# Attention over a sequence: layer 3 by quarters of the batch, scores transposed on VectorE

**Profiler page.** The page is one execution under the profiler, slowest core; times in us unless marked ns, Lnnn a source line. Parts: engine busy times, 40 slices in busy tenths (PEclk is TensorE's granted clock), DMA queues, the critical chain, the costliest instruction groups (busy, mean ns, idle before and its releaser), DMA issues.

```text
span 281.3 us, 5786 instructions
## 1 busy us (share of the span) xinstructions
PE 261.9 (93%) x2230; PEld 85.5 (30%) x2230; DVE 224.7 (80%) x317; ACT 157.4 (56%) x267; POOL 204.2 (73%) x142
## 2 busy tenths in 40 slices
PE   7994999999999979999989979999999999799884
PEld 5541223322322222233223213223223222222152
DVE  2779799698897967996896776996979869666785
ACT  2531565774675555567637717557655755657611
POOL 8750000199699599898797797996997996998560
PEclk9999799999999999999999979999999999999999
DMA  6998999999799899998999899999999898980401
GB/s 108 168 187 166 157 150 236 225 153 279 159 151 240 220 150 298 192 162 299 161 150 328 128 161 323 157 177 299 154 204 270 141 276 185 286 363 1 132 19 21
DMA packets 212515, 53.71 MB, mean 191 GB/s; under 512 B 205144, under 2 KB 205704, under 8 KB 212488
## 3 DMA queue, kind: packets, MB, share of 16 engines
q1 hardware_dynamic: 208112, 52.31, 84.8%
q10 hardware_dynamic: 3800, 0.48, 1.1%
q0 software_dynamic: 576, 0.56, 0.9%
HBM read 53.20 MB, written 0.13 MB: 190 GB/s over the span
## 4 chain that ended last, share of the span: by engine, by line
SPq 56%; PE 21%; DMA 7%; DVE 6%; issue 5%; POOL 3%; ACT 1%; DVEq 0%; POOLq 0%; ACTq 0%
SPq L243 51%; PE pA L454 7%; DMA squares<-in_L_rec_sequence_emb 6%; SPq L265 5%; PE pB L464 4%; PE pL L487 3%; PE pL L480 3%; PE pB L501 2%; DVE X L685 2%; DVE HidA L822 1%; DMA b_sb<-in_L_rec_b 1%; PE pL L529 1%; DVE X L692 1%; POOL squares L238 1%; ACT G L325 1%
## 5 line engine op out<-in xcount | busy, mean ns | idle before, releaser
L662 POOL TENSOR_TENSOR mix<-mix 128x520 f32<-128x520 f32 (+5 forms) x48 | 95.6, 1992 | 4.5
L316 ACT ACTIVATE HidA<-HidA,VA 128x512 f32<-128x512 f32 x100 | 67.0, 724 | 39.6 <-DVE HidA L822 39.6
L651 POOL TENSOR_TENSOR mix<-seq_sb,E 128x4096 f32<-128x4096 f32 (+2 forms) x12 | 76.2, 6351 | 5.2 <-ACT E L348 4.8
L325 ACT ACTIVATE G<-pL,bias 128x512 f32<-128x512 f32 x100 | 60.6, 688 | 30.2 <-PE pL L487 30.2
L685 DVE STREAM_TRANSPOSE X<-squares 128x1024 f32<-128x1024 f32 x50 | 61.8, 1236 | 12.7 <-DMA squares<-in_L_rec_sequence_emb 12.7
L692 DVE SCALAR_TENSOR_TENSOR X<-pT,P_pair,X 128x512 f32<-128x512 f32 x100 | 69.7, 737 | 0.2
L454 PE MATMUL pA<-X,w_seq 64*64 64x512 f32 x400 | 54.0, 609 | 9.9 <-DVE HidA L822 9.5
L822 DVE TENSOR_TENSOR HidA<-pA,UA 128x1024 f32<-128x1024 f32 x50 | 59.7, 1194 | 3.9 <-PE pA L454 3.7
L454 PE MATMUL pA<-X,w_sb 64*64 64x512 f32 x400 | 53.5, 603 | 0.0
L480 PE MATMUL pL<-HidA,w2A 64*64 64x512 f32 x400 | 47.6, 591 | 1.8 <-DVE bias L732 1.8
L464 PE MATMUL pB<-X,wB 128*32 128x512 f32 x400 | 48.2, 600 | 0.0
(11 more groups left out here) (130 smaller groups left out, 139.5 us busy)
## 6 DMA issues: line engine op xcount, KB each, us to landing
seq_sb<-in_L_rec_sequence_emb SPq DMA_DIRECT2D x12, 2048.0 KB, 10.3
squares<-in_L_rec_sequence_emb SPq DMA_DIRECT2D x92, 256.0 KB, 5.1
squares<-in_L_rec_sequence_emb SPq DMA_DIRECT2D x9, 128.0 KB, 3.7
seq_sb<-in_L_rec_sequence_emb SPq DMA_DIRECT2D x1, 1024.0 KB, 5.0
squares<-in_L_rec_sequence_emb POOLq DMA_DIRECT2D x4, 128.0 KB, 5.5
mask_i<-in_r_mask SPq DMA_DIRECT2D x1, 400.0 KB, 5.1
squares<-in_L_rec_sequence_emb ACTq DMA_DIRECT2D x3, 128.0 KB, 4.6
tgt_sb<-in_L_rec_target_emb SPq DMA_DIRECT2D x1, 128.0 KB, 2.3
```

The source lines that it names most:

```text
L316: last = nc.scalar.activation(h, h, ACT.Tanh, scale=0.5, bias=VA[:, 4 * u + i:4 * u + i + 1])
L325: nc.scalar.activation(G[p % NG][:, :], pL2[p % 4][:, :], ACT.Tanh, scale=0.5, bias=bias2[:, 0:1])\
L651: nc.gpsimd.tensor_tensor(mix[:, 0:k, 0:n, 0:D], seq_sb[c % RING][:, 0:k, 0:n, :], e[:, 0:k, 1:n + 1].unsqueeze(3).to_broadcast([P, k, n, ...
L662: nc.gpsimd.tensor_tensor(mix[:, 0:k, 0:n, :], mix[:, 0:k, 0:n, :], mix[:, 0:k, n:2 * n, :], ALU.add)\
```

**Starting point.**

- time, median of 2 runs: 281.02 us (280.05 to 281.99)
- profiled execution: 283.14 us, span 281.3 us, granted clock 0.988
- busy: PE 261.9 us (93%), DVE 224.7 (80%), POOL 204.2 (73%), ACT 157.4 (56%)
- DMA queue q1: 208112 packets, 52.31 MB, 84.8% of 16 engines
- layer 3, L501: 176 records of 128x512, busy 21.6 us, mean 609 ns
- row copy, L332: 11 x 687 ns on ScalarE (full blocks)
- quad transposition, L685: 50 x 1,236 ns on VectorE, 128x1,024
- chain that ended last: SyncE's queue (squares, L243) 51%, PE 21%, DMA 7%, DVE 6%

**Reference program.**

```python
B, S, D = (512, 200, 64); POS_DIM = 2; H1, H2 = (80, 40); NEG_INF = -1000000000.0
tgt = jnp.broadcast_to(target_emb[:, None, :], (B, S, D))
pos = jnp.broadcast_to(pos_emb[None, :, :], (B, S, POS_DIM))
tgt = jnp.concatenate([tgt, pos], axis=-1) @ proj_w + proj_b
din = jnp.concatenate([tgt, sequence_emb, tgt - sequence_emb, tgt * sequence_emb], axis=-1)
h = jax.nn.sigmoid(din @ w1 + b1)
h = jax.nn.sigmoid(h @ w2 + b2)
score = (h @ w3 + b3)[..., 0]
score = jnp.where(mask == 0, jnp.float32(NEG_INF), score)
attn = jax.nn.softmax(score, axis=-1)
return jnp.einsum('bs,bsd->bd', attn, sequence_emb)
```

**Patch.** Layer 3 now makes one matmul of 128 columns per pair and batch quarter: strip `j` of the tile takes the columns of `G` that belong to quarter `j` of every 32 samples' group, read with a step of 32 elements, and accumulates all 8 pairs, so that each strip holds 16 steps in its rows. The tile is then 128x128 and lies in a bank of layer 2 (`pL2[0]`), behind layer 1's last units in the order. VectorE transposes it within its 32x32 squares, PSUM to PSUM, as the first of now five softmax steps. The row copy on ScalarE and the transposition on TensorE are gone; the last bias, which the row copy added, is taken from the preset value of masked scores instead, so the preset is a tensor_scalar in place of a memset. The buffers `rows` become `crossed_sb`.

```diff
     NT = P // TILE
-    PPT = BLK // 2 // NT
+    PPT = BLK // 2
...
-        rows = [sb(f"rows{r}", [P, 512]) for r in range(2)]
+        crossed_sb = [sb(f"crossed_sb{r}", [P, Q * D]) for r in range(2)]
...
 
         def bank3(c):
-            return {NBLK - 2: pA[:, 512:1024], NBLK - 1: pL2[0]}.get(c, pB)
-
-        def bank_st(c):
-            return {NBLK - 2: pA[:, 512:1024], NBLK - 1: pL2[1]}.get(c, pL2[0])
+            return pA[:, 512:1024] if c == NBLK - 2 else pL2[0]
...
-        SOFT, PART, LAST = 4, 6, 4
+        SOFT, PART, LAST = 5, 6, 4
...
-            def copy_rows(c):
-                act.wait_ge(s_l3, c + 1)
-                if c >= 2:
-                    act.wait_ge(s_st, c - 1)
-                nc.scalar.activation(rows[c % 2][:, :].rearrange("p (r k) -> p r k", k=SQ),
-                                     bank3(c)[:, :].rearrange("p (k r) -> p r k", r=TILE), ACT.Identity,
-                                     bias=bias3[:, 0:1]).then_inc(s_rows, 1)
-
             def exponentials(c):
-                act.wait_ge(s_soft, SOFT * c + 3)
+                act.wait_ge(s_soft, SOFT * c + 4)
...
                     first_units(2 * n)
-                c = block_of_last_group(n - L3_LAG)
-                if c is not None and c < NBLK - 2:
-                    copy_rows(c)
                 if 0 <= g < NGRP:
                     for j in range(4):
                         second_layer(4 * g + j)
                 if n < NGRP:
                     first_units(2 * n + 1)
-            copy_rows(NBLK - 2)
-            copy_rows(NBLK - 1)
             exponentials(NBLK - 2)
...
-            def layer3(c, groups):
+            def layer3(c):
+
+                if c == NBLK - 2:
+                    pe.wait_ge(s_za, NQ)
                 if c < NBLK - 2:
-                    pe.wait_ge(s_zb, groups)
+                    pe.wait_ge(s_g, last_pair(c) + 2)
                 else:
-                    pe.wait_ge(s_za, NQ)
-                pe.wait_ge(s_g, last_pair(c) + 1)
-                per = pairs_of(c) // NT
-                for k in range(per):
+                    pe.wait_ge(s_g, last_pair(c) + 1)
+                for k in range(pairs_of(c)):
+                    p = c * BLK // 2 + k
+                    columns = G[p % NG][:, :].rearrange("p (l m j h) -> p j m h l", l=SQ, m=Q, j=NT)
                     for j in range(NT):
-                        p = c * BLK // 2 + j * per + k
-                        last = nc.tensor.matmul(bank3(c)[j * TILE:(j + 1) * TILE, :], w3s[:, k, :], G[p % NG][:, :],
-                                                start=(k == 0), stop=(k == per - 1))
+                        last = nc.tensor.matmul(bank3(c)[j * TILE:(j + 1) * TILE, 0:P].rearrange("p (m h l) -> p m h l", m=Q, h=2),
+                                                w3s[:, k, :], columns[:, j, :, :, :], start=(k == 0),
+                                                stop=(k == pairs_of(c) - 1))
                 last.then_inc(s_l3, 1)
-
-            def transpose_scores(c):
-                pe.wait_ge(s_rows, c + 1)
-                for q in range(Q):
-                    last = nc.tensor.transpose(bank_st(c)[:, q * P:(q + 1) * P], rows[c % 2][:, q * P:(q + 1) * P],
-                                               ident[:, :])
-                last.then_inc(s_st, 1)
...
-                c = block_of_last_group(n - L3_LAG)
-                if c is not None and n < NGRP:
-                    layer3(c, n)
                 if 0 <= g < NGRP and n != NGRP - 1:
                     layer2_last(g)
                 if n < NGRP:
-                    if c is not None:
-                        pe.wait_ge(s_rows, c + 1)
                     layer1_last(n)
-                    if c is not None:
-                        pe.wait_ge(s_g, 4 * g + 1)
-                        transpose_scores(c)
-            layer3(NBLK - 2, NGRP)
-            layer3(NBLK - 1, NGRP)
-            transpose_scores(NBLK - 2)
-            transpose_scores(NBLK - 1)
+                c = block_of_last_group(n - L3_LAG)
+                if c is not None and n < NGRP:
+                    layer3(c)
+            layer3(NBLK - 2)
+            layer3(NBLK - 1)
...
+            def preset(r):
+
+                nc.gpsimd.tensor_scalar(masked[r][:, :, 1:BLK + 1], bias3[:, :].unsqueeze(2).to_broadcast([P, Q, BLK]),
+                                        NEG_INF, None, ALU.add).then_inc(s_fill, 1)
+
+            pool.wait_ge(s_vset, BIAS_SET)
             for r in range(2):
-                nc.gpsimd.memset(masked[r][:, :, 1:BLK + 1], NEG_INF).then_inc(s_fill, 1)
+                preset(r)
             nc.gpsimd.memset(acc[:, :, :], 0.0).then_inc(s_tree, 1)
...
                 if c + 2 < NBLK:
-                    nc.gpsimd.memset(masked[c % 2][:, :, 1:BLK + 1], NEG_INF).then_inc(s_fill, 1)
+                    preset(c % 2)
...
-                nc.vector.tensor_tensor(bias3[:, :], pL2[1][:, 8:9], b3_sb[:, :], ALU.add).then_inc(s_vset, 1)
+                nc.vector.tensor_scalar(bias3[:, :], pL2[1][:, 8:9], b3_sb[:, 0:1], -1.0, ALU.add, ALU.mult)\
+                  .then_inc(s_vset, 1)
...
             def softmax_step(c):
 
                 n = steps_of(c)
-                x = n // NT
-                scores = bank_st(c)[:, :].rearrange("p (q j x) -> p q j x", q=Q, j=NT)[:, :, :, 0:x]
-                new_max = bank_st(c)[:, :].rearrange("p (q x) -> p q x", q=Q)[:, :, TILE - 1:TILE]
-                dve.wait_ge(s_st, c + 1)
+                scores = bank3(c)[:, P:2 * P].rearrange("p (q x) -> p q x", q=Q)
+                new_max = scores[:, :, TILE - 1:TILE]
+                dve.wait_ge(s_l3, c + 1)
+                nc.vector.transpose(bank3(c)[:, P:2 * P], bank3(c)[:, 0:P]).then_inc(s_soft, 1)
+                dve.wait_ge(s_soft, SOFT * c + 1)
                 dve.wait_ge(s_fill, c + 1)
                 if c == 0:
                     dve.wait_ge(s_mask, 16)
-                nc.vector.copy_predicated(
-                    masked[c % 2][:, :, 1:n + 1].rearrange("p q (j x) -> p q j x", j=NT),
-                    mask_i[:, :, c * BLK:c * BLK + n].rearrange("p q (j x) -> p q j x", j=NT),
-                    scores).then_inc(s_soft, 1)
-                dve.wait_ge(s_soft, SOFT * c + 1)
+                nc.vector.copy_predicated(masked[c % 2][:, :, 1:n + 1], mask_i[:, :, c * BLK:c * BLK + n],
+                                          scores[:, :, 0:n]).then_inc(s_soft, 1)
+                dve.wait_ge(s_soft, SOFT * c + 2)
                 nc.vector.tensor_reduce(new_max, masked[c % 2][:, :, 0:n + 1], AX.X, ALU.max).then_inc(s_soft, 1)
-                dve.wait_ge(s_soft, SOFT * c + 2)
+                dve.wait_ge(s_soft, SOFT * c + 3)
                 if c >= 2:
                     dve.wait_ge(s_exp, c - 1)
                 nc.vector.tensor_tensor(shifted[c % 2][:, :, 0:n + 1], masked[c % 2][:, :, 0:n + 1],
```

More of the change, by code:

```diff
@@ L183, in din_attention_program @@
         s_l3 = sem("layer3_done")
-        s_rows = sem("rows_copied")
-        s_st = sem("scores_transposed")
         s_fill = sem("scores_preset")
@@ L375, in _ @@
                 act.wait_ge(s_crossed, c - SHARED)
-                nc.scalar.activation(rows[c % 2][:, 0:k * D], crossed[c][:, 0:k * D], ACT.Copy).then_inc(s_back, 1)
+                nc.scalar.activation(crossed_sb[c % 2][:, 0:k * D], crossed[c][:, 0:k * D], ACT.Copy).then_inc(s_back, 1)
         @block.tensor
@@ L541, in bring_back @@
                     there = slice((1 - h) * HALF, (2 - h) * HALF)
-                    last = nc.tensor.matmul(sums[c][there, 0:k * D], ident[half, half], rows[c % 2][half, 0:k * D],
+                    last = nc.tensor.matmul(sums[c][there, 0:k * D], ident[half, half], crossed_sb[c % 2][half, 0:k * D],
                                             start=False, stop=True)
```

**After the run.** Run time went up by 3.3%.

The kernel after takes 289.94 us (median of 11 runs, 287.4 to 291.15) against 280.39 us for the kernel before on the same chips (10 runs): the ratio is 1.033, 95% interval 1.0284 to 1.0377. The change made it 3.3% slower. The profiled execution has a span of 288.4 us at a granted clock of 0.994.

The account below looks back on a forecast made before the run. The prediction took TensorE and the DMA engines both to bound the loop. From 281.0 us it took 1.0 for eleven blocks and 1.5 for the tail, giving 278.5, then added half a microsecond for GpSimd: 279.0 us, range 275.5 to 288.

Parts of the forecast that it names:

- matmuls of 128 columns keep pace: Layer 3 in the loop: 64 short matmuls stay at 1.92 us a call plus about 0.2 us for weight loads.
- the way to the other side: Layer 3's moving operand, step 32, read at half speed: about 3.9 us a call, 295 us; slower by over 2%: 0.20.
- The transfers bound the loop as much as TensorE: In the loop both bound the kernel, DMA share 0.93 and 0.96; near saturation, transfers allow about 1 us over eleven blocks.
- A stall of 0.2 to 0.3 us per block from the longer VectorE chain: In the loop, layer 3, softmax, quad transposition and targets get as long as TensorE's next two stages: 0.2 to 0.3 us.
- The wait for ScalarE's row copy: Per block in the loop, TensorE loses this wait besides the 0.66 us score transposition; no separate size given.
- VectorE's transposition itself: VectorE's added transposition in the softmax chain, priced at about 0.2 us.
- The gain of 1.5 us in the tail: At the end, VectorE's 2.02 us idle for the last block but one's scores shrinks; 1.5 us gained after its 0.25 us transposition.
- GpSimd's dearer preset: GpSimd's preset costs more; with its disturbed order, half a microsecond was added to the forecast.

**Why the prediction was wrong.**

**The main cause.** Layer 3 reads its moving operand, the 128 columns of `G` for one quarter of the batch, one by one from places 32 elements apart, and TensorE took that operand at half speed. A call went from 1.92 us to between 3.73 and 3.90 us, at the same granted clock of 1.00, and the kernel from 280.39 to 289.94 us. With nothing altered but the order in which the same columns are read, two neighbours together before each jump, the call took 2.03 us and the kernel 275.1 us, ratio 0.9936 (0.9895 to 0.9977) to the kernel before, where the change as made has 1.033. With neighbouring columns throughout, and as many matmuls and weight loads as in the change, it was 1.93 us and a ratio of 0.9992 (0.9954 to 1.0031). The kernel before, given nothing but the step of 32, took 305.37 us, ratio 1.10.

**The step that failed: that matmuls of 128 columns keep pace, so that a layer 3 call stays at 1.92 us plus 0.2 us for weight loads.** It took 3.73 to 3.90 us. The pace was read from matmuls at the end of the kernel that read their operand in runs of 64 neighbouring elements. For neighbouring columns it was right: 64 short records with four times the weight loads took 1.93 us a call, so even the 0.2 us for loads was not needed. But those rows said nothing of an operand in which no two successive columns are neighbours, and no matmul of the loop before had one. The pace had been carried from one access pattern to another. The price of the strided read, about 3.9 us a call if TensorE reads it at half speed, was written down as the way to the other side, with the right size; a slowdown of over 2% got a chance of 0.20, and the sum was made without it.

**How much of it reached the end.** That rival put the time at 295 us: eleven calls of 1.4 us net each, 15.4 us in all, less 1.5 us in the tail. (Its own figures, 3.9 less 1.92 less the transposition's 0.66 us, give 1.3 us a call and 294 us.) Measured are 9.55 us between the medians. The two pages show the difference: TensorE's busy time rose by 14.6 us (261.9 to 276.5), and its idle time in the span fell from 19.4 us (281.3 less 261.9) to 11.9 us (288.4 less 276.5). Most of the idle time that went was TensorE's wait, before layer 1, for VectorE to add the targets: 9.5 us in the kernel before, 2.3 us after. Behind it stood the squares: VectorE's quad transposition waited 12.7 us in eight waits for their transfers, and 4.1 us in two waits in the kernel after. The first 7.5 us of new work filled such gaps, and the rest came through to the end. When the gaps are gone everything comes through: with the long matmuls, going from a step of 4 to a step of 32 raised TensorE's busy time by 9.6 us (285.9 to 295.5) and the span by 9.6 us (294.6 to 304.2).

**The transfers bound the loop as much as TensorE: right.** With pairs of neighbours instead of the slow reads, TensorE's busy time is 255.3 us, 6.6 us less than in the kernel before, and the time falls by only 1.9 us (276.99 to 275.1). Its chain is again SyncE's queue for 38%, beside TensorE for 37%, and the DMA share from 20 to 242 us is 0.97.

**A stall of 0.2 to 0.3 us per block from the longer VectorE chain: TensorE's matmuls show none.** The wait for the added targets shrank, as told above. The last step of the softmax frees the bank into which layer 2's first part writes, and the profile puts eleven waits of its weight loads, 3.4 us in all, down to that step. But each is 0.30 us or little more, and the usual gap between two such groups of weight loads is 0.28 us. The matmuls go on without a break: where the wait stands, layer 2's first part starts 0.86 us after the layer 1 matmuls in front of it (137.29 to 138.15 us), and 0.86 us where there is none (145.81 to 146.67 us):

```profile
137.29 1.04 PE L435 MATMUL pA<-X,w_sb 64*64 64x512 f32 x8
138.15 1.90 PE L461 MATMUL pL<-HidA,w2A 64*64 64x512 f32 x16
...
145.81 1.04 PE L435 MATMUL pA<-X,w_sb 64*64 64x512 f32 x8
146.67 1.90 PE L461 MATMUL pL<-HidA,w2A 64*64 64x512 f32 x16
```

The wait for ScalarE's row copy, which the change was to save, was of the same kind: the weight loads of the kernel before stood 8.3 us in eleven waits for it, and its matmuls show no idle time there in the loop. VectorE's transposition itself was put at 0.2 us and takes 0.33 us.

**The gain of 1.5 us in the tail: right as a mechanism, and eaten by layer 3.** From the start of the last `w2B` matmuls of layer 2 to the end it was 18.9 us before (262.44 to 281.3) and is 19.1 us after (269.31 to 288.4). VectorE's wait before the scores of the last block but one fell from 2.02 to 1.49 us only, because the call that makes them takes 3.83 us. With pairs of neighbours that call takes 2.05 us, VectorE does not wait there at all, and the same stretch takes 17.5 us (255.69 to 273.2): 1.4 us gained. So of the 7.1 us by which the span of the change grew, 6.9 us came before this stretch.

**GpSimd's dearer preset: no effect that can be seen.** It was given a part of half a microsecond. It takes 370 ns in place of 152 ns, thirteen times, on an engine that waits 54.1 us in front of it.

**What to carry to other kernels.**

Before a matmul's moving operand is read in another order, look at which of its columns follow each other in float32: here two neighbours at a time, or every second element, cost next to nothing (2.0 us a call against 1.93 us), and every fourth or every 32nd element doubled the time. Where a layout change is to save a copy or a transposition, first try a pattern whose innermost run takes two elements that lie together. Here it was had by swapping the two innermost loops of the pattern and giving the result the same order; that moves samples to other rows, which has to be allowed for where they are read, and that part was not built here. And a rate taken from a profile holds for the access pattern it was taken from.

**What the runs showed of the hardware.**

Of five ways of reading the same number of float32 columns, a call of 64 records took 1.93 us with neighbours, 2.00 to 2.04 us with a step of 2, 2.01 to 2.08 us with pairs 32 apart, 3.85 to 3.90 us with a step of 4 and 3.73 to 3.90 us with a step of 32. So it isn't the distance of the jumps that costs here. The three quick ways take two columns or more from any 16 bytes that they visit, one after the other, and the two slow ways take one. The Trainium skill, page SBUF — State Buffer, section "Door 1: The DMA port swizzle", says that consecutive accesses to the same 16-byte line run at full bandwidth, that at least two hits per line are needed, and that one can therefore stride for free up to 4 float32 elements. The runs agree with the two hits (steps of 2, and pairs). They don't agree with a free step of 4, which has one column in each 16 bytes and cost the full 3.90 us.

The weight loads, which read the same weights in both kernels, are slower beside the strided matmuls: the median load of layer 3 took 126 ns in the change as made and 110 ns with neighbouring columns.

A surplus beyond the doubling was seen only with the step of 32 in 512-column matmuls: 1,252 ns a record against 1,076 ns with a step of 4 and 609 ns with neighbouring columns. Its cause stays open.

ScalarE showed no such price in PSUM: its row copy in the kernel before read 512 columns of PSUM with a step of 32 elements and took 687 ns, and its tanh, another function, took 688 ns for 512 columns of PSUM without a step.
